# One of eight relations gets its own mixed weights and a fifth matrix product

### What does this kernel compute?

```python
def _rel_graph_conv(h, src, dst, etypes, norm, basis, comp, bias, loop_w, apply_relu):
    hb = jnp.einsum('nd,bdo->bno', h, basis)          # 4 products of 512 x 512
    coef = comp[etypes]                               # 8 relations x 4 bases
    m = coef[:, 0, None] * hb[0][src]
    for b in range(1, basis.shape[0]):
        m = m + coef[:, b, None] * hb[b][src]
    m = m * norm[:, None]
    agg = jax.ops.segment_sum(m, dst, num_segments=n)
    out = agg + bias + h @ loop_w
    ...
h = _rel_graph_conv(emb, src, dst, etypes, edge_norm, basis0, comp0, bias0, loop0, True)
h = _rel_graph_conv(h, src, dst, etypes, edge_norm, basis1, comp1, bias1, loop1, False)
```

### Which lines change?

For relation 0 the four weight matrices are mixed once a layer by its coefficients (four instructions of 128x2048 on VectorE, into the space of `hT`), and TensorE multiplies each tile by this mixed matrix as a fifth product, which ScalarE copies to slab 0 of `mix`. ScalarE starts, and VectorE adds to, the seven other slabs only. The store of the first half waits for the copy as well.

```diff
-        MIX = (BASES - 1) * R8
+        MIXED = R8 - 1
+        MIX = (BASES - 1) * MIXED
+        PRODUCTS = BASES + 1
+        first_weights = m.hT[:, :, :, :].rearrange("p b k n -> p (b k n)").rearrange("p (k d) -> p k d", k=KC)
+        weights_mixed, direct = sem("weights_mixed"), sem("direct")
         BANKS = 6
-        bank = lambda t, j: m.ps[:, 2 + (t * BASES + j) % BANKS, :]
+        bank = lambda t, j: m.ps[:, 2 + (t * PRODUCTS + j) % BANKS, :]
...
                         sp.wait_ge(mixed, t * MIX + MIX - (1 - o) * HALF)
+                        if o == 0:
+                            sp.wait_ge(direct, t + 1)
...
                 v.wait_ge(few_in, 32)
+                ch.link(v.tensor_scalar(first_weights, weights[:, 0, :, :], m.comp[:, 0:1], None, ALU.mult))
+                for j in range(1, BASES):
+                    last = v.scalar_tensor_tensor(out=first_weights, in0=weights[:, j, :, :], scalar=m.comp[:, j:j + 1],
+                                                  in1=first_weights, op0=ALU.mult, op1=ALU.add)
+                    if j < BASES - 1:
+                        ch.link(last)
+                last.then_inc(weights_mixed, 1)
                 for t in range(T):
                     b = t % 2
                     for j in range(1, BASES):
-                        for r in range(R8):
+                        for r in range(1, R8):
...
-                    for r in range(R8):
-                        if r % HALF == 0:
+                    for r in range(1, R8):
+                        if r in (1, HALF):
                             wait_at_least(a, stored[b][r // HALF], t // 2 * 16)
                         last = a.activation(mix[b][:, r, :], bank(t, 0), ACT.Copy, scale=m.comp[:, r * BASES:r * BASES + 1])
                         last.then_inc(begun, 1)
-                        if r == 1 and t + 1 < T:
+                        if r == 2 and t + 1 < T:
                             keep_turned(t + 1)
...
                     for j in range(1, BASES):
-                        a.wait_ge(multiplied, t * BASES + j + 1)
+                        a.wait_ge(multiplied, t * PRODUCTS + j + 1)
                         a.activation(hb[:, b, j, :], bank(t, j), ACT.Copy).then_inc(hb_set, 1)
+                    a.wait_ge(multiplied, (t + 1) * PRODUCTS)
+                    a.activation(mix[b][:, 0, :], bank(t, BASES), ACT.Copy).then_inc(direct, 1)
+                    a.wait_ge(direct, t + 1)
+                    a.sem_inc(hb_set, 1)
                     a.wait_ge(h_ready, t + 1)
                     a.activation(rows_of(t), m.own_bias[:, :], ACT.Copy)
                     if t + 2 < T:
                         rows(t + 2)
...
-                    for j in range(BASES):
-                        wait_at_least(pe, hb_set, t * BASES + j + 1 - BANKS)
+                    for j in range(PRODUCTS):
+                        wait_at_least(pe, hb_set, t * PRODUCTS + j + 1 - BANKS)
+                        if j == BASES and t == 0:
+                            pe.wait_ge(weights_mixed, 1)
                         for k in range(KC):
-                            last = pe.matmul(bank(t, j), hT_all[:, t * D + k * P:t * D + (k + 1) * P], weights[:, j, k, :],
+                            last = pe.matmul(bank(t, j), hT_all[:, t * D + k * P:t * D + (k + 1) * P], weights[:, j, k, :] if j < BASES else first_weights[:, k, :],
                                              start=k == 0, stop=k == KC - 1)
```

More of the change, by code:

```diff
@@ L2027, in _ @@
                     for j in range(1, BASES):
-                        for r in range(R8):
+                        for r in range(1, R8):
                             if j == 1:
-                                v.wait_ge(begun, t * R8 + r + 1)
+                                v.wait_ge(begun, t * MIXED + r)
                             else:
-                                v.wait_ge(mixed, t * MIX + (j - 2) * R8 + r + 1)
-                            if r == 0:
-                                v.wait_ge(hb_set, t * BASES + j + 1)
+                                v.wait_ge(mixed, t * MIX + (j - 2) * MIXED + r)
+                            if r == 1:
+                                v.wait_ge(hb_set, t * PRODUCTS + j + 1)
                             v.scalar_tensor_tensor(
@@ L2063, in _ @@
                     b = t % 2
-                    a.wait_ge(multiplied, t * BASES + 1)
-                    for r in range(R8):
-                        if r % HALF == 0:
+                    a.wait_ge(multiplied, t * PRODUCTS + 1)
+                    for r in range(1, R8):
+                        if r in (1, HALF):
                             wait_at_least(a, stored[b][r // HALF], t // 2 * 16)
@@ L2070, in _ @@
                         last.then_inc(begun, 1)
-                        if r == 1 and t + 1 < T:
+                        if r == 2 and t + 1 < T:
                             keep_turned(t + 1)
-                    a.wait_ge(begun, (t + 1) * R8)
+                    a.wait_ge(begun, (t + 1) * MIXED)
                     a.sem_inc(hb_set, 1)
```

### What does the profiler show before the change?

The page is one execution under the profiler, slowest core; times in us unless marked ns, Lnnn a source line. Parts: engine busy times, 40 slices in busy tenths (PEclk is TensorE's granted clock), DMA queues, the critical chain, the costliest instruction groups (busy, mean ns, idle before and its releaser), DMA issues. The chain is left out here.

```text
span 2841.1 us, 33104 instructions
## 1 busy us (share of the span) xinstructions
PE 2267.1 (80%) x7361; PEld 1102.2 (39%) x7362; DVE 2062.0 (73%) x4037; ACT 1462.1 (51%) x3780; POOL 1448.0 (51%) x1265
## 2 busy tenths in 40 slices
PE   1987657899996997868988962997499955699988
PEld 1744434444442443323333431332333324344445
DVE  6898878176766716985776991655599978799876
ACT  0038862188883003436653532664366635688854
POOL 0000000077772476987777996775277720477700
PEclk9989988999998998989999995999599985799999
DMA  2000040300003022338784344776112132477710
GB/s 105 19 1 1 1 159 0 104 3 3 3 3 137 12 52 59 126 119 275 207 263 103 120 149 149 216 211 164 8 43 46 46 93 83 147 206 205 199 46 26
DMA packets 128567, 278.03 MB, mean 98 GB/s; under 512 B 33762, under 2 KB 36599, under 8 KB 128443
## 3 DMA queue, kind: packets, MB, share of 16 engines
q0 software_dynamic: 62480, 150.74, 20.4%
q1 hardware_dynamic: 65962, 125.83, 12.5%
HBM read 208.77 MB, written 67.34 MB: 97 GB/s over the span
## 5 line engine op out<-in xcount | busy, mean ns | idle before, releaser
L157 POOL DMA_INDIRECT recA<-rec_blk,pos_blk x170 | 424.5, 2497 | 72.6 <-issue 41.2
L1641 PE MATMUL ps<-rows,stage 128*128 128x512 f32 x704 | 350.2, 622 | 139.4 <-DMA rows<-rel_table,ix_src 128.7
L1574 POOL DMA_INDIRECT rows<-rel_table,ix_src x352 | 344.5, 979 | 121.7 <-issue 57.9
L1623 DVE TENSOR_TENSOR region<-region,ps 128x512 f32 x352 | 241.8, 687 | 136.0 <-PE ps L1641 108.2
L1477 POOL DMA_INDIRECT rows<-xt_table,ib x208 | 202.7, 974 | 206.7 <-ACT ib L1445 142.5
L152 POOL COPY pos_blk<-posC 125x5 uint32 (+1 forms) x34 | 12.9, 379 | 554.6 <-POOLq L876 554.4
L2101 PE MATMUL ps<-region,own 128*128 128x512 f32 x640 | 287.6, 609 | 0.0
L1966 PE MATMUL ps<-region,rows 128*128 128x512 f32 x640 | 276.3, 592 | 0.0
L1641 PEld LDWEIGHTS ps<-rows,stage 128*128 128x128 f32 x704 | 121.2, 192 | 365.2 <-issue 238.2
L157 POOL DMA_INDIRECT recC<-rec_blk,pos_blk x170 | 224.5, 1320 | 72.6 <-issue 42.5
L1350 DVE TENSOR_REDUCE rows<-ps 128x8 f32<-128x1024 f32 x208 | 242.1, 1219 | 23.3 <-PE ps L1403 19.7
(11 more groups left out here) (365 smaller groups left out, 4283.5 us busy)
## 6 DMA issues: line engine op xcount, KB each, us to landing
rel_table<-region SPq DMA_DIRECT2D x20, 1024.0 KB, 4.3
rel_table<-rows SPq DMA_DIRECT2D x20, 1024.0 KB, 4.3
xt_table<-stage SPq DMA_DIRECT2D x40, 256.0 KB, 2.1
region<-xt_table SPq DMA_DIRECT2D x10, 1024.0 KB, 14.0
region<-in_w SPq DMA_DIRECT2D x9, 1024.0 KB, 22.1
region<-in_spline_wT SPq DMA_DIRECT2D x8, 1024.0 KB, 5.4
region<-in_basis SPq DMA_DIRECT2D x8, 1024.0 KB, 8.8
count_table<-region SPq DMA_DIRECT2D x10, 640.0 KB, 2.9
```

The lines of the kernel that those rows point to most:

```text
L157: pool.indirect_dma_start(out=self.table, out_offset=bass.IndirectOffsetOnAxis(ap=m.pos_blk[:, u, j:j + 1], axis=0), in_=m.rec_blk[:, u, j ...
L1574: pool.indirect_dma_start(out=m.rows[:, c % G, :], out_offset=None, in_=table, in_offset=bass.IndirectOffsetOnAxis(ap=index[:, c:c + 1], a ...
L1623: v.tensor_tensor(acc, acc, m.ps[:, 2 * s, :], op=ALU.add).then_inc(added, 1)
L1641: pe.matmul(m.ps[:, 2 * s, :], onehot[:, c % HOT, :], m.rows[:, g, :], start=True, stop=True).then_inc(summed, 1)
```

### What were the times without the change?

| | |
|---|---|
| time, median of 3 (lowest to highest) | 2844.06 us (2837.74 to 2846.02) |
| the profiled execution's own time | 2842.78 us |
| its span | 2841.1 us |
| busy: TensorE, VectorE, ScalarE, GpSimd | 2267.1, 2062.0, 1462.1, 1448.0 us |
| mean granted clock of TensorE, share of full speed | 0.915 |
| stage `relational`, layer 1: first to last multiply-add starts | 1101.5 to 1269.8 us |
| stage `relational`, layer 2: the same | 1539.2 to 1699.3 us |

### Did it help?

About level: a run takes 0.4% more time than it did.

| | before | after |
|---|---|---|
| time, median of 11 executions each (lowest to highest) | 2840.87 us (2834.56 to 2852.66) | 2852.03 us (2847.38 to 2860.59) |
| ratio of the two, 95% interval | | 1.004 (1.0028 to 1.0053) |
| the profiled execution's own time, its span | 2842.78, 2841.1 us | 2860.59, 2858.9 us |
| second set of runs, medians | 2822.03 us (13: 2811.55 to 2833.41) | 2852.2 us (4: 2850.04 to 2852.88) |
| ratio of the second set, 95% interval | | 1.0106 (1.0078 to 1.0133) |

The change makes the kernel slower, by 11 us in the first set and by 30 us in the second. The changed kernel takes the same time in both sets; the kernel before does not, and the last experiment shows where in it two of its executions differ.

A forecast was written before the change was run, and what follows sets the result against it. TensorE was taken to set the pace in both relational layers, VectorE just behind, with GpSimd ending the second layer. First layer +26 us, second 12 us saved, sum +14 us: 2858 us, range 2836 to 2882 us.

The forecast's parts named there:

- The tile grows to about 19.7 us: Both relational layers: a fifth TensorE product of 3.4 us, ScalarE wait 0.2 us longer, tile from 16.12 to about 19.7 us.
- VectorE idles 5.7 us a tile: Relational tiles: with three multiply-adds (2.0 us) fewer, VectorE works 14.0 us of each tile and idles 5.7.
- The mixing falls into VectorE's idle start: Start of each relational layer: mixing the weights, about 10 us, fits where VectorE is idle anyway.
- VectorE ends 28 us later in each layer: Both relational layers: last multiply-adds end some 6 us after TensorE, not 14, so VectorE ends about 28 us later.
- The first stage grows by 26 us: First relational layer: VectorE's later end moves the stage's end, +26 us.
- The second stage shrinks by 12 us: Second relational layer: GpSimd issues about six a tile, not three, and is done with VectorE; 12 us saved.
- The sum, +14 us: Whole kernel: both layers' changes together +14 us, giving 2858 us.
- The way to the other side, that the product hides in waits,: Rival: tiles stay near 16 us, GpSimd's tail shrinks by some ten issues, about 2828 us; chance of faster 0.10.
- If GpSimd gained nothing, near 2895 us: Whole kernel, the case that GpSimd gains nothing from VectorE's new idle time: near 2895 us.

The follow-up runs named there:

- the last experiment: Both kernels, no edit, run and profiled once more: the kernel before 2822.4 us (2822.03 us beside them), the changed kernel 2852.2 us.

### Why the prediction came out right

The main cause: the fifth product lies on TensorE's chain of every tile, and that chain, not VectorE, set the pace. A kernel that only added the product, with VectorE's work left as it was, took 222.1 us for the first relational stage, against 222.0 for the change and 200.2 for the kernel before. A kernel that only took the three multiply-adds away kept its tiles at 16.12 us and became 10 us faster (2804.24 against 2814.26 us). The first layer's stage shows the loss, +21.8 us. In the second layer GpSimd had ended the stage before the change, with 23 scatters to issue after VectorE in the profiled execution; the longer tiles give it room for all of them, so there the stage became 11.3 us shorter although VectorE ends 32.6 us later in it, and the kernel loses 11 us in all. The mechanism was right; that the sum came so near is in part luck, as the steps below show.

- *The tile grows to about 19.7 us, since the wait for ScalarE follows the last product whatever their number.* Right: 19.79 us instead of 16.12. The product takes 3.43 us of it, and the wait is 1.96 us instead of 1.72, 0.24 us more for the direct copy's own completion.
- *VectorE idles 5.7 us a tile.* Right: 5.78 us. What the busier engine was spared turned into waiting, since it was TensorE that set the tile.
- *The mixing falls into VectorE's idle start.* Right: it took 1.51 + 7.13 = 8.6 us, where 10 were forecast, and the first multiply-add of the second layer started 16.6 us after the stage did, against 17.2 before. In the timeline of the changed kernel, second layer:

```profile
1550.86 1.51 DVE L2031 TENSOR_SCALAR hT<-region,comp 128x2048 f32<-128x2048 f32 x1 [4.66 <-DMA own_bias<-in_bias]
1552.41 7.13 DVE L2033 SCALAR_TENSOR_TENSOR hT<-region,comp,hT 128x2048 f32<-128x2048 f32 x3
1563.83 14.00 DVE L2048 SCALAR_TENSOR_TENSOR region<-region,comp 128x512 f32<-128x512 f32 x21 [4.30 <-ACT region L2091]
```

- *VectorE ends 28 us later in each layer.* Nearly: 25.7 us from the start of the first stage, 32.6 us in the second. The forecast took every tile alike. In the second layer VectorE's pace shows three tiles of the changed kernel that took 1.7 us more, and none of the kernel before. Two of them have a mean granted clock of 0.92 and 0.91, that is, a part of the tile ran at 1.2 of 2.4 GHz. In the first layer such tiles stood already before the change (18.0 instead of 16.3 us, a granted clock of 0.89 in one). Windows of TensorE alone in the changed kernel, second layer, an ordinary tile and a slow one behind it (us, busy, granted clock as a share of 2.4 GHz, share of the DMA engines, GB/s):

```profile
1594.30:1611.60 17.30, 17.30 (x42) 1.00 0.38 123
1614.20:1633.10 18.90, 18.90 (x41) 0.92 0.36 114
```

- *The first stage grows by 26 us.* 21.8 us in the first profiles. The term that was off is the end of that stage: the 8.6 us from VectorE's end to the next stage in the kernel before were taken as what always follows VectorE. Only 4.7 us of them are the last store; GpSimd still had three issues to make there, the last at 1274.88 us, and held the stage 4 us longer. Against the second profile of that kernel, in which GpSimd was done early, the stage grows by 27.4 us.
- *The second stage shrinks by 12 us, since GpSimd's tail goes.* 11.3 us in the first profiles, and by the mechanism named: about six issues a tile were forecast and 6.5 made in the eight tiles that it needed, and GpSimd issued its last work 31 us before VectorE ended. The size is luck twice over. VectorE was put 28 us later and ended 32.6 us later, but 9 us were put between its end and the stage's, where 4.7 us were measured, and the two errors cancel. And the tail's length was read from one execution and taken as fixed: in another execution of the unchanged kernel 12 issues were left instead of 23, its stage took 208.0 us, and beside it the changed kernel's stage, 216.6 us, is 8.6 us longer and not shorter.
- *The sum, +14 us.* +11 us in the first set of runs (2852.03 against 2840.87), +30 us in the second (2852.2 against 2822.03). The time of the changed kernel was forecast as 2858 us and is 2852 in both sets. What moves is the kernel before; in the two executions of it that were profiled, 24 us apart, it moves with GpSimd's tail.
- *The way to the other side, that the product hides in waits,* did not happen: with the product alone added the kernel took 2857.29 us against 2814.26.
- *If GpSimd gained nothing, near 2895 us.* With GpSimd's scatters taken out of the second stage altogether, the stage takes 182.5 us before the change and 215.0 us after: 32.6 us is what TensorE's longer tiles cost there when no shorter tail pays for them. With the 21.8 us of the first layer that is 54 us, and 2840.87 + 54 = 2895 us. The two kernels with the scatters taken out took 2909.87 and 2963.33 us, one execution each, 53.5 us apart.

### What carries over to other kernels?

Where one engine sets the pace of a tile and another is only just behind (here 15.99 us of work in 16.12), work moved to the first is a loss of about its length there. Read which of them waits for which at each tile, and include the waits that follow the last piece of work: here they did not shrink. Look for a third engine at the end of the stage: here GpSimd, shut out by a busy VectorE, turned idle time of VectorE into up to 44 us of shorter tail, so that a wait on one engine was worth more than the work. Read how far behind the last engine's end the stage ends from an execution without such a tail. Where the length of the tail differs between executions, one profile of it is one sample; profile the kernel before twice ahead of giving it a price.

### What did the runs show of the hardware?

GpSimd's scatters nearly stop while VectorE runs multiply-adds of two SBUF inputs one after the other: an issue of 1.19 us took 6.98, 12.28 or 26.84 us, until VectorE paused. The Trainium skill, "SBUF — State Buffer", section "SBUF: two separate sides", says that VectorE and GpSimd share a pair of ports under an exclusive lock, which a VectorE operation with two SBUF inputs holds against a GpSimd operation that reads SBUF, for the whole instruction. The traces agree that the one is shut out by the other, but the end of an instruction did not let it in: one issue hung across some forty multiply-adds of 0.67 us each. What let it in was a pause. In the eight profiles 106 issues took over 2.5 us, and every one ended 1.06 us (1.055 to 1.072) after VectorE's first pause since it began; the shortest of these pauses was 0.015 us. Early in a tile several issues took 1.4 to 1.7 us each beside the multiply-adds, and beside the mixing's instructions of 2.35 us an issue took 2.08 us. Timeline of the kernel before (first profile), an issue that hangs over the end of a tile and VectorE's next tile behind a pause of 0.19 us:

```profile
1563.41 8.96 POOL L157 DMA_INDIRECT recA<-rec_blk,pos_blk  x1 [0.30 <-issue]
1571.50 15.99 DVE L2035 SCALAR_TENSOR_TENSOR region<-region,comp 128x512 f32<-128x512 f32 x24 [0.19 <-ACT region L2078]
```

VectorE paused at 1571.31 us, and the issue ended at 1572.37 us, 0.9 us after VectorE had started again. In the changed kernel, an issue beside the mixing:

```profile
1556.13 2.08 POOL L157 DMA_INDIRECT recA<-rec_blk,pos_blk  x1 [0.30 <-issue]
```

How many issues slip through beside a busy VectorE differs from one execution of the same program to another: 27 in the ten tiles of the second layer in one profile of the kernel before (37 made by VectorE's end, 10 of them before its first tile) and 38 in the other. With the tail of the first layer that makes 22.6 of the 24 us between the two executions. What decides it was not found, and no run here was made for it. The time of that kernel does not differ by chance from one execution to the next alone: all eleven executions in the first set took 2834.56 us or more, and 36 later ones 2807.45 to 2838.47 us.
